# A fused window-attention block on one Trainium2 core: columns and values of two steps in a row, a new order on VectorE, GpSimd and SyncE, and the MLP's turn in two parts

## The chip, the cores and the metric

The kernel runs on one core of one Trainium2 chip. The metric is the device time of one execution in microseconds; the table of the section after next has the runs. Engines: PE (TensorE), DVE (VectorE), ACT (ScalarE), POOL (GpSimd) and SP (SyncE, which issues DMAs here).

## The reference

For eight images of 32 x 32 tokens with 384 channels (12 heads of 32), in float32:

```python
h = layernorm(x, n1_w, n1_b)
win, pad_hw = window_partition(h, 14)            # 9 windows of 14 x 14, padded
q, k, v = win @ qkv_w + qkv_b                    # by head
attn = (q * scale) @ k.T + rel_h + rel_w         # positions from rel_pos_h, rel_pos_w
out = softmax(attn) @ v
x = x + window_unpartition(out @ proj_w + proj_b)
h2 = layernorm(x, n2_w, n2_b)
return x + gelu(h2 @ lin1_w + lin1_b) @ lin2_w + lin2_b
```

## The kernel before

Two stages follow each other, each with its own order written out by hand for every engine; semaphores tie the engines together. Values are split in a high and a low float32r part where a product needs more than one pass, so a product is three matmuls.

**Stage 1, attention.** Three groups of four heads (g = 0, 1, 2) per image, each group as two steps n = 2g and 2g + 1 of two heads. One pass of `first` and `second` on PE does the attention of group (i, g) and, between its parts, all projections of the next group (ni, ng). `first` runs the next group's Q, positions, V and K products in the bank pair `pa` and puts the scores of both steps (`scores`, bank pair `ps`) between them; VectorE takes their maxima (`maxima`). Then come the *columns*: for twelve units u (L329 on) PE computes the scores again, turned, with the maximum already subtracted by a row of Xs, into one of two banks of `pt`; ScalarE takes the exponential into one of four buffers P (`exps`); and for each pair of units s PE multiplies P with V into `po` (`values`, two heads side by side at partitions 0 and 64). The order on PE is: columns of a pair, then values of the pair before, then turns (transposes through the identity) of the positions (`turn_rel`), V (`turn_v`) or, for g = 1 and not in the last image, the next image's normalised x (`turn_x`, scaled by ScalarE in `scale_x` and split by VectorE in `split_h`). Where the text says a boundary, it means the end of `second` and the start of the next `first`.

Operands of scores and columns are placed by DMA in slots z = n % 2: Q (`place_q`) and positions (`place_rel`) into Xs by SP, K (`place_k`) into Ks by POOL. The positions go through DRAM: SP and POOL store them (`keep`, `rest_out`) and read them back shifted (`windows_in`, `rest_in`). The result goes AOraw to AOn (`place_values`, POOL, with the softmax sums to Dn); VectorE takes reciprocals, SP stores them, POOL spreads them over the heads (`spread`, into R), VectorE divides (`divide`), SP stores the heads (`store`). `place_values` of a group's first step waits until `store` of the group before has left AOn. Each queue is in order. Before the change:

- VectorE: Q's low parts, maxima, reciprocals of the group before, maxima, K's low parts, `normalise` (g = 1), `rel_out`, `divide`, `v_tiles`, `split_h` (g = 1), `statistics` (g = 0).
- POOL: `place_k` and `place_values` of the second step, `load_x` (g = 0, twelve DMAs), `rest_out`, rows of maxima, `rest_in`, `spread`, `rstd` (g = 1), `place_k` and `place_values` of a first step.
- SP: `place_q`, `place_rel` of the second step, `keep`, sums, `windows_in`, rows of maxima, `store`, `place_q`, `place_rel` of the next group's first step.

**Stage 2, the MLP.** Sixteen chunks of 512 tokens. Per chunk PE runs lin1 (108 matmuls), then lin2 in twelve blocks of twelve, with the next chunk's projection behind block 1 and its three turns (`turn`, bank pair `pX`) behind block 7. The third turn reuses the bank of the first, so it waits for ScalarE's `scale` of it.

Of the kernel before, what the change touches and what calls it, by code (L numbers as in the profile page):

```python
# [48 lines left out]
LN_AT = (0, 2, 5, 7, 9)  # L49
# [78 lines left out]
def stage1(nc, ctx, dram, t):  # L128
# [33 lines left out]
    Wqkv, RB, ident = t["Wqkv"], t["RB"], t["ident"]  # L162

# [47 lines left out]
    def _(pe):  # L211
# [79 lines left out]
        def scores(i, n, pairs):  # L291
# [3 lines left out]
            for w in pairs:  # L295
                if w == 0:
                    pe.wait_ge(s_q[z], 32 * (3 * i + n // 2 + 1))
                    pe.wait_ge(s_k[z], 64 * (3 * i + n // 2 + 1))
                    pe.wait_ge(s_rel[z], 32 * (3 * i + n // 2 + 1))
# [28 lines left out]
        def columns(i, n, u):  # L328
# [8 lines left out]
            wait(pe, s_exp, 12 * (6 * i + n) + u - 1)  # L337
            bank = pt[:, u % 2]
# [22 lines left out]
        def values(i, n, s):  # L361
# [19 lines left out]
            for k, (rows, vals, p0, at, nq) in enumerate(parts):  # L381
                for e in range(2):
                    p = P[:, (2 * s + e) % 4]
# [6 lines left out]
        def first(i, g, last, uses):  # L390
# [29 lines left out]
            for s in range(NU // 2):  # L420
                columns(i, n, 2 * s)
                columns(i, n, 2 * s + 1)
                if s > 0:
                    values(i, n, s - 1)
                elif more:
                    qkv_part(ni, ng, n, "k1", uses, 2)
                if s == 0:
                    turn_max(i, n + 1, uses)
                if more and s >= 3:
                    turn_rel(ni, ng, s - 3, n + 1, uses)  # L430

        def second(i, g, last, uses):
# [5 lines left out]
            norm = g == 1 and not last  # L438
            for s in range(NU // 2):
                columns(i, n, 2 * s)  # L440
                columns(i, n, 2 * s + 1)
                if s == 0:
                    values(i, n - 1, NU // 2 - 1)
                else:
                    values(i, n, s - 1)
                if more and 1 <= s < 3:
                    for k in range(2 * s - 2, min(2 * s, 3)):
                        turn_v(k, n, uses)
                if norm and s >= 2:
                    for k in range(LN_AT[s - 2], LN_AT[s - 1]):  # L450
                        turn_x(i + 1, k, uses)
            values(i, n, NU // 2 - 1)
# [29 lines left out]
    def _(act):  # L482
# [65 lines left out]
        def exps(i, n, u):  # L548
# [3 lines left out]
            wait(act, s_pv, N + u - 3)  # L552
            p, bank = P[:, u % 4], pt[:, u % 2]
# [55 lines left out]
        def second(i, g, last, uses):  # L609
            n = 2 * g + 1  # L610
            norm = g == 1 and not last
            for u in range(NU):
                exps(i, n, u)
                if u == 1:
                    values_out(i, n - 1, 2)
                if u in (5, 9):
                    values_out(i, n, u // 4 - 1)
                if norm and u >= 5 and u % 2:
                    for k in range(LN_AT[u // 2 - 2], LN_AT[u // 2 - 1]):
                        scale_x(i + 1, k, uses)  # L620
            values_out(i, n, 2)
            pads(6 * i + n + 2)
# [21 lines left out]
    def _(dve):  # L644
# [107 lines left out]
        def group(i, g, first, last, uses):  # L752
# [21 lines left out]
            if more:  # L774
                rel_out(ni, ng, n + 1, uses)
            if g or not first:
                divide(pi, pg)
            if more:
                v_tiles(ni, ng, n + 1, uses)
                if norm:  # L780
                    split_h(i + 1, uses)
# [25 lines left out]
    def _(pool):  # L807
# [45 lines left out]
        def load_x(i):  # L853

            for j in range(NT):
# [3 lines left out]
        def group(i, g, first, last, uses):  # L859
# [7 lines left out]
            if g == 0 and not last:  # L867
                load_x(i + 1)
# [9 lines left out]
            if g == 1 and not last:  # L878
                rstd(i + 1)
# [3 lines left out]
            place_values(i, n)  # L883

# [20 lines left out]
    def _(sp):  # L905
# [40 lines left out]
        def group(i, g, first, last, uses):  # L946
# [15 lines left out]
            if g or not first:  # L962
                store(pi, pg)
            if more:
                q1, r2 = uses(n, "q1"), uses(n + 1, "R2")
                place_q(ni, 2 * ng, ((s_pf[q1[0]], q1[1] + 1),))
                place_rel(ni, 2 * ng, ((s_pf[r2[0]], r2[1] + 1),))

# [122 lines left out]
def stage2(nc, ctx, dram, t):  # L1091
# [56 lines left out]
    def _(pe):  # L1148
# [15 lines left out]
        def turn(c, p):  # L1164

            pe.wait_ge(s_xhat, c + 1)
            for k in range(KB):
# [31 lines left out]
        def chunk(c, p, end):  # L1199
# [5 lines left out]
            if end < 2:  # L1205
                turn(c + 1, 1 - p)
            lin2(c, range(8, FB))
# [4 lines left out]
        turn(0, 0)  # L1212
# [185 lines left out]
def window_attention_block(nc, dram):  # L1398
    with ExitStack() as ctx:
        t = {}  # L1400
        for name, shape, dt in (
# [11 lines left out]
                ("P", [128, 4, 2 * CUT], F32), ("AOraw", [128, 2, TOK], F32), ("AOn", [128, TOK], F32),  # L1413
# [99 lines left out]
```

## Time and profile before

| | us |
|---|---|
| median of 3 runs (lowest, highest) | 2218.38 (2213.4, 2221.44) |
| the profiled execution | 2209.81 |
| its span | 2207.9 |
| PE busy in it | 2043.3 (93%) |
| DVE, ACT, POOL busy | 1135.6, 749.7, 626.6 |

Stage 1 runs to about 1229 us, the MLP's first projection starts at 1257. The profiled execution lies 8.6 us below the median of the runs. A group's start is read from PE's timeline: the first Q matmul (L238) behind the values, at 612.47 and 656.65 for instance. In the timeline rows a run of equal instructions is one row, with the time from its first start to its last end; as matmuls overlap, the difference of two rows' starts tells what the first one costs.

### The profile page before, as it was taken

How to read it: one execution, taken by the hardware profiler on the slowest of the kernel's cores; microseconds unless marked ns; L12 is line 12 of the kernel's file. 1: busy time of each engine (PE TensorE's matmuls, PEld its weight loads, DVE VectorE, ACT ScalarE, POOL GpSimd, SP SyncE). 2: the span in 40 equal slices, each digit the busy share in tenths (PEclk: the TensorE clock that was granted, in tenths of full speed). 3: DMA queues.
4: the chain of work that ended last, by engine and by line, in shares of the span. 5: the costliest groups of instructions: out<-in, count | busy, mean ns of one | idle time of the engine just before them, and what ended most of it. 6: DMA issues, size and time to landing. Idle time of an engine off the chain costs nothing. (4 is left out here: it accounts for less than half of the span.)

```text
span 2207.9 us, 35414 instructions
## 1 busy us (share of the span) xinstructions
PE 2043.3 (93%) x13536; PEld 1728.8 (78%) x13536; DVE 1135.6 (51%) x2326; ACT 749.7 (34%) x1637; POOL 626.6 (28%) x965
## 2 busy tenths in 40 slices
PE   3799999999999999989998479999999999999999
PEld 2577777777777777777776369999999999999998
DVE  5355464564655645646544174555455554455553
ACT  4245454454554544544443221111111111111111
POOL 1432534334344344343332121111111111111110
PEclk9899999999999999999997789999999999999999
DMA  2655767656767566566665321111111111110000
GB/s 84 133 122 139 166 144 153 142 127 157 159 142 160 138 155 135 134 154 147 144 144 127 120 100 44 44 39 33 43 43 43 43 43 43 43 43 27 16 30 29
DMA packets 150988, 216.80 MB, mean 98 GB/s; under 512 B 79544, under 2 KB 110756, under 8 KB 150857
## 3 DMA queue, kind: packets, MB, share of 16 engines
q1 hardware_dynamic: 100728, 132.69, 22.6%
q0 software_dynamic: 50128, 82.34, 17.9%
q8 instruction: 84, 1.38, 0.3%
q14 instruction: 48, 0.39, 0.1%
HBM read 69.64 MB, written 46.79 MB: 53 GB/s over the span
## 5 line engine op out<-in xcount | busy, mean ns | idle before, releaser
L1194 PE MATMUL pY<-W,Hd 128*128 128x384 f32 x2304 | 408.7, 335 | 0.0
L1181 PE MATMUL pH<-h2T,W 128*128 128x512 f32 x1728 | 397.2, 391 | 6.3 <-DVE h2T L1288 6.3
L1194 PEld LDWEIGHTS pY<-W,Hd 128*128 128x128 f32 x2304 | 399.9, 188 | 1.2
L1181 PEld LDWEIGHTS pH<-h2T,W 128*128 128x128 f32 x1728 | 325.7, 189 | 73.9 <-issue 6.7
L238 PE MATMUL pa<-hT,Wqkv 128*128 128x512 f32 x1296 | 373.0, 414 | 2.1 <-DVE hT L679 1.6
L739 DVE TENSOR_REDUCE Mx<-ps 98x2 f32<-98x392 f32 (+2 forms) x576 | 276.7, 522 | 151.8 <-PE ps L307 124.9
L238 PEld LDWEIGHTS pa<-hT,Wqkv 128*128 128x128 f32 x1296 | 231.0, 197 | 40.3 <-issue 5.4
L1230 ACT ACTIVATE GH<-pH,lb 128x512 f32<-128x512 f32 x192 | 132.5, 690 | 376.8 <-PE pH L1181 370.4
L358 PE MATMUL pt<-Xs,Ks 128*98 128x196 f32 (+2 forms) x1920 | 237.0, 266 | 1.1 <-DMA Xs<-M 1.1
L358 PEld LDWEIGHTS pt<-Xs,Ks 128*98 128x98 f32 (+2 forms) x1920 | 201.2, 170 | 31.0 <-ACT P L555 15.6
L555 ACT ACTIVATE P<-pt 98x392 f32<-98x392 f32 x384 | 169.5, 492 | 159.6 <-PE pt L358 157.8
L384 PE MATMUL po<-P,V 98*33 98x196 f32 (+2 forms) x1920 | 194.1, 323 | 0.0
L307 PE MATMUL ps<-Ks,Xs 127*98 127x196 f32 x768 | 127.6, 280 | 53.6 <-DMA Xs<-RT 49.6
L307 PEld LDWEIGHTS ps<-Ks,Xs 127*98 127x98 f32 x768 | 102.8, 179 | 91.3 <-issue 54.0
L1296 DVE CAST Hd<-GH 128x512 fp32r<-128x512 f32 x192 | 102.3, 533 | 137.9 <-ACT GH L1230 137.7
L1334 POOL TENSOR_TENSOR X<-X,pb 128x384 f32<-128x384 f32 x64 | 80.2, 1284 | 312.9 <-DMA X<-in_x 312.9
L1223 ACT ACTIVATE GH<-pX,n2b,n2w 128x512 f32<-128x512 f32 x48 | 35.8, 776 | 362.1 <-PE pX L1172 350.7
L1298 DVE TENSOR_TENSOR Hd<-GH,Hd 128x512 fp32r<-128x512 f32 x192 | 153.9, 801 | 6.6
L1160 PE MATMUL pX<-Wp,A 128*128 128x384 f32 x576 | 105.0, 339 | 29.4 <-DVE A L1256 27.9
L205 POOL DMA_DIRECT2D TS<-positions_rest x192 | 111.4, 602 | 63.4 <-DMA positions_rest<-TS 61.1
L384 PEld LDWEIGHTS po<-P,V 98*33 98x33 f32 (+2 forms) x1920 | 91.1, 110 | 44.3 <-issue 1.1
L1160 PEld LDWEIGHTS pX<-Wp,A 128*128 128x128 f32 x576 | 102.2, 192 | 30.0 <-issue 28.1
(129 smaller groups left out, 2364.1 us busy)
## 6 DMA issues: line engine op xcount, KB each, us to landing
Xs<-Q SPq DMA_DIRECT2D x96, 256.0 KB, 6.3
Ks<-K POOLq DMA_DIRECT2D x96, 256.0 KB, 5.4
Xs<-RT SPq DMA_DIRECT2D x96, 224.0 KB
positions_windows<-TS SPq DMA_DIRECT2D x96, 165.4 KB
Ks<-K POOLq DMA_DIRECT2D x96, 128.0 KB, 6.4
AOn<-AOraw POOLq DMA_DIRECT2D x96, 128.0 KB, 6.8
R<-sums POOLq DMA_DIRECT2D x24, 512.0 KB, 8.0
heads_out<-AOn SPq DMA_DIRECT2D x24, 512.0 KB, 5.5
```

The costliest lines, as they stand in the source:

```text
L205: pool.dma_start(dst, src).then_inc(s_rrp, 16)
L238: mm = pe.matmul(bank[:, :], Wqkv[:, a, k, col], hT[:, b, k, tok], start=(k == 0 and (a, b) == (0, 0)), stop=(k == KB - 1 and a == 1))
L307: mm = pe.matmul(ps[0:HALF, e, 196 * d:196 * d + 196], Qe[:, AT[2 * w + d]:AT[2 * w + d] + HALF], Ke[:, 196 * w:196 * w + 196], start=True ...
L358: mm = pe.matmul(bank[0:rows, at:at + nq], lhs, Xs[:, z, e, q0:q0 + nq], start=a == 0, stop=a == 1)
L384: mm = pe.matmul(bank[64 * e:64 * e + HD + 1, at:at + nq], vals(e), p[0:rows, p0:p0 + nq], start=k == 0 and kind != "own", stop=k == len(p ...
L555: act.activation(p[0:HALF, 0:392], bank[0:HALF, 0:392], ACT.Exp).then_inc(s_exp, 1)
L739: dve.tensor_reduce(dst, src, AX.X, ALU.max).then_inc(s_red, 1)
L1160: mm = pe.matmul(bank[:, 0:DIM], A[:, a, k, 128 * j:128 * j + 128], Wp[:, b, k, :], start=(k == 0 and (a, b) == (0, 0)), stop=(k == G - 1 ...
L1181: mm = pe.matmul(pH[:, m % 2], W1[:, a, k, 128 * m:128 * m + 128], hT[:, b, k], start=(k == 0 and (a, b) == (0, 0)), stop=(k == KB - 1 and ...
L1194: mm = pe.matmul(pY[:, j, 0:DIM], Hd[:, a, m, 128 * j:128 * j + 128], W2[:, b, m], start=(m == 0 and (a, b) == (0, 0)), stop=(m == FB - 1 ...
L1230: act.activation(GF[:, m % 2, :], pH[:, m % 2], ACT.Gelu, bias=t["lb1"][:, m:m + 1]).then_inc(s_gelu, 1)
L1298: dve.tensor_tensor(Hd[:, 1, m], GF[:, m % 2], Hd[:, 0, m].bitcast(F32), ALU.subtract).then_inc(s_gl, 1)
```

## The change

PE does columns of four units, then values of two pairs; columns use the two banks of `pt` and the two of `ps` in turn, P has six buffers. In `first` the values of pair 5 still wait for `second`, where they now stand behind its second pair of columns. Turns stand between values. VectorE divides behind V's tiles. SP places Q and the positions of the next first step before it stores the heads. POOL loads x behind `spread`: the first six tiles at the end of g = 2, two images ahead, the other four (six DMAs) in g = 0; image 1 is loaded whole in the first group. `rstd` moves to the end of g = 0. In the MLP block 8 of lin2 stands between the second and the third turn.

```diff
@@ module @@
-LN_AT = (0, 2, 5, 7, 9)
@@ stage1 @@
+    def columns_bank(u):
+        return (pt if u % 4 < 2 else ps)[:, u % 2]
@@ -293,6 +297,8 @@

             N, z = 6 * i + n, n % 2
             for w in pairs:
+                if w == 0 and z == 0:
+                    wait(pe, s_exp, 12 * N)
                 if w == 0:
@@ -334,8 +340,10 @@
                 pe.wait_ge(s_t1f, min(3 * i + n // 2 + 2, G * B))
             if u == 1:
                 pe.wait_ge(s_mf, 3 * i + n // 2 + 1)
-            wait(pe, s_exp, 12 * (6 * i + n) + u - 1)
-            bank = pt[:, u % 2]
+            if u == 2:
+                pe.wait_ge(s_red, 12 * (6 * i + n + 2 - z))
+            wait(pe, s_exp, 12 * (6 * i + n) + u - 3)
+            bank = columns_bank(u)
@@ -380,7 +388,7 @@
-                    p = P[:, (2 * s + e) % 4]
+                    p = P[:, (2 * s + e) % 6]
@@ -420,14 +428,14 @@
             for s in range(NU // 2):
                 columns(i, n, 2 * s)
                 columns(i, n, 2 * s + 1)
-                if s > 0:
-                    values(i, n, s - 1)
-                elif more:
-                    qkv_part(ni, ng, n, "k1", uses, 2)
                 if s == 0:
+                    if more:
+                        qkv_part(ni, ng, n, "k1", uses, 2)
                     turn_max(i, n + 1, uses)
-                if more and s >= 3:
-                    turn_rel(ni, ng, s - 3, n + 1, uses)
+                for v in {1: (0,), 3: (1, 2), 5: (3, 4)}.get(s, ()):
+                    values(i, n, v)
+                    if more and v >= 2:
+                        turn_rel(ni, ng, v - 2, n + 1, uses)

         def second(i, g, last, uses):

@@ -436,20 +444,35 @@
             ni, ng = next_group(i, g)
             more = g < G - 1 or not last
             norm = g == 1 and not last
+            def turns(vs, xs):
+                if more:
+                    for k in vs:
+                        turn_v(k, n, uses)
+                if norm:
+                    for k in xs:
+                        turn_x(i + 1, k, uses)
+
             for s in range(NU // 2):
                 columns(i, n, 2 * s)
                 columns(i, n, 2 * s + 1)
-                if s == 0:
+                if s == 1:
                     values(i, n - 1, NU // 2 - 1)
-                else:
-                    values(i, n, s - 1)
-                if more and 1 <= s < 3:
-                    for k in range(2 * s - 2, min(2 * s, 3)):
-                        turn_v(k, n, uses)
-                if norm and s >= 2:
-                    for k in range(LN_AT[s - 2], LN_AT[s - 1]):
-                        turn_x(i + 1, k, uses)
-            values(i, n, NU // 2 - 1)
+                    values(i, n, 0)
+                    turns((0,), ())
+                if s == 3:
+                    turns((1,), ())
+                    values(i, n, 1)
+                    turns((2,), (0,))
+                    values(i, n, 2)
+                    turns((), (1,))
+                if s == 4:
+                    turns((), (2,))
+                if s == 5:
+                    turns((), (3,))
+                    for v in (3, 4, 5):
+                        values(i, n, v)
+                        turns((), (v + 1,))
+            turns((), (7, 8))
@@ -549,8 +572,8 @@
             kind, e, w = UNITS[u]
             N = 12 * (6 * i + n)
             act.wait_ge(s_st, N + u + 1)
-            wait(act, s_pv, N + u - 3)
-            p, bank = P[:, u % 4], pt[:, u % 2]
+            wait(act, s_pv, N + u - 5)
+            p, bank = P[:, u % 6], columns_bank(u)
@@ -609,16 +632,24 @@
         def second(i, g, last, uses):
             n = 2 * g + 1
             norm = g == 1 and not last
+            scaled = {7: (0, 1), 9: (2,), 11: (3, 4)}
             for u in range(NU):
                 exps(i, n, u)
-                if u == 1:
+                if u == 3:
                     values_out(i, n - 1, 2)
-                if u in (5, 9):
-                    values_out(i, n, u // 4 - 1)
-                if norm and u >= 5 and u % 2:
-                    for k in range(LN_AT[u // 2 - 2], LN_AT[u // 2 - 1]):
+                if u == 7:
+                    values_out(i, n, 0)
+                if norm:
+                    for k in scaled.get(u, ()):
                         scale_x(i + 1, k, uses)
+            values_out(i, n, 1)
+            if norm:
+                for k in (5, 6):
+                    scale_x(i + 1, k, uses)
             values_out(i, n, 2)
+            if norm:
+                for k in (7, 8):
+                    scale_x(i + 1, k, uses)
             pads(6 * i + n + 2)

         def image(i, last):
@@ -773,12 +804,12 @@
                 normalise(i + 1)
             if more:
                 rel_out(ni, ng, n + 1, uses)
+            if more:
+                v_tiles(ni, ng, n + 1, uses)
             if g or not first:
                 divide(pi, pg)
-            if more:
-                v_tiles(ni, ng, n + 1, uses)
-                if norm:
-                    split_h(i + 1, uses)
+            if norm:
+                split_h(i + 1, uses)
             if g == 0 and not last:
                 statistics(i + 1)

@@ -850,9 +881,9 @@
-        def load_x(i):
-
-            for j in range(NT):
+        def load_x(i, tiles):
+
+            for j in tiles:
@@ -864,8 +895,6 @@
             place_k(i, n + 1, ())
             if g or not first:
                 place_values(pi, 2 * pg + 1)
-            if g == 0 and not last:
-                load_x(i + 1)
             if more:
                 rest_out(ni, ng, uses(n, "T4"))
             waits(pool, (s_mf, 3 * i + g + 1))
@@ -875,12 +904,17 @@
                 rest_in(pool, ng)
             if g or not first:
                 spread(pi, pg, *([(s_rr, 48 * (3 * ni + ng + 1))] if more else []))
-            if g == 1 and not last:
-                rstd(i + 1)
+            if g == 0 and not last:
+                load_x(i + 1, range(NT) if first else range(6, NT))
+            if g == G - 1 and i + 2 < B:
+                waits(pool, (s_ht, 9 * (i + 2)))
+                load_x(i + 2, range(6))
             if more:
                 k1 = uses(n, "k1")
                 place_k(ni, 2 * ng, ((s_pf[k1[0]], k1[1] + 1),))
             place_values(i, n)
+            if g == 0 and not last:
+                rstd(i + 1)
@@ -959,12 +993,12 @@
                 windows_in(sp, ng)
             evacuated(uses(n + 1, "M"))
             max_rows(sp, n + 1)
-            if g or not first:
-                store(pi, pg)
             if more:
                 q1, r2 = uses(n, "q1"), uses(n + 1, "R2")
                 place_q(ni, 2 * ng, ((s_pf[q1[0]], q1[1] + 1),))
                 place_rel(ni, 2 * ng, ((s_pf[r2[0]], r2[1] + 1),))
+            if g or not first:
+                store(pi, pg)
@@ -1161,10 +1195,11 @@
-        def turn(c, p):
-
-            pe.wait_ge(s_xhat, c + 1)
-            for k in range(KB):
+        def turn(c, p, ks):
+
+            if ks[0] == 0:
+                pe.wait_ge(s_xhat, c + 1)
+            for k in ks:
                 bank = pX[:, (7 * p + CT + k) % 2]
                 if k == 2:
                     pe.wait_ge(s_hf, KB * c + 1)
@@ -1203,13 +1238,16 @@
                 project(c + 1, 1 - p)
             lin2(c, range(2, 8))
             if end < 2:
-                turn(c + 1, 1 - p)
-            lin2(c, range(8, FB))
+                turn(c + 1, 1 - p, range(2))
+            lin2(c, range(8, 9))
+            if end < 2:
+                turn(c + 1, 1 - p, range(2, KB))
+            lin2(c, range(9, FB))
-        turn(0, 0)
+        turn(0, 0, range(KB))
@@ window_attention_block @@
-                ("P", [128, 4, 2 * CUT], F32), ...
+                ("P", [128, 6, 2 * CUT], F32), ...
```

## Rows read from the trace of the kernel before

**Rows 1.** Windows: start:end, length, busy PE, PEld, DVE, ACT, POOL; granted clock; DMA share; GB/s

```profile
612.50:656.70 44.20, 44.02 (x355) 34.71 (x355) 21.95 (x48) 21.73 (x55) 14.80 (x27) 1.00 0.63 142
656.70:706.10 49.40, 45.56 (x356) 36.04 (x354) 25.78 (x60) 21.57 (x54) 21.38 (x39) 0.97 0.71 155
...
945.80:997.90 52.10, 46.39 (x358) 36.70 (x355) 25.80 (x60) 21.57 (x54) 21.29 (x39) 0.93 0.68 148
...
674.80:678.30 3.50, 3.23 (x13) 2.88 (x14) 1.62 (x4) 0.00 (x0) 0.00 (x0) 0.53 0.78 253
```

**Rows 2.** TensorE's waits: engine, line, releaser, us in total, times, longest

```profile
PE ps L307 <- DMA Xs<-RT: 49.6, 18, 11.0
...
PE pX L1172 <- ACT GH L1223: 7.4, 15, 0.5
...
PE pa L287 <- DVE RT L722: 6.1, 7, 1.2
```

**Rows 3.** TensorE in order of time, one group (start, us, what, count)

```profile
633.80 0.89 PE L358 MATMUL pt<-Xs,Ks 128*98 128x196 f32 x8
634.53 0.88 PE L238 MATMUL pa<-hT,Wqkv 128*128 128x512 f32 x3
...
636.96 0.98 PE L358 MATMUL pt<-Xs,Ks 128*98 128x196 f32 x8
637.87 0.86 PE L384 MATMUL po<-P,V 98*33 98x196 f32 x8
638.66 0.97 PE L358 MATMUL pt<-Xs,Ks 128*98 128x196 f32 x8
...
675.07 0.95 PE L307 MATMUL ps<-Ks,Xs 127*98 127x196 f32 x4 [3.35 <-DMA Xs<-RT]
```

**Rows 4.** POOL in order of time, around the group start at 656.65

```profile
654.59 1.01 POOL L838 DMA_DIRECT2D AOn<-AOraw  x2 [7.97 <-issue]
...
656.28 0.56 POOL L850 DMA_DIRECT2D Ks<-K  x1
...
660.01 7.17 POOL L857 DMA_DIRECT2D X<-in_x  x12
```

**Rows 5.** TensorE in order of time, end of a g = 1 group

```profile
611.31 0.64 PE L227 MATMUL pa<-ident,X 112*128 112x112 f32 x4
611.88 0.61 PE L384 MATMUL po<-P,V 112*33 112x112 f32 x8
```

**Rows 6.** TensorE in order of time, the MLP's turn

```profile
1507.50 1.03 PE L1172 MATMUL pX<-ident,XH 128*128 128x128 f32 x8
1509.04 0.66 PE L1172 MATMUL pX<-ident,XH 128*128 128x128 f32 x4 [0.51 <-ACT GH L1223]
```

**Rows 7.** VectorE in order of time, around the same group start

```profile
646.34 1.23 DVE L750 TENSOR_TENSOR AOn<-AOn,R 128x1024 f32<-128x1024 f32 x1 [0.28 <-DMA R<-sums]
...
651.06 0.61 DVE L697 COPY V<-pa 112x64 f32<-112x64 f32 x4 [0.83 <-PE pa L274]
...
672.29 0.35 DVE L745 RECIPROCAL Dr<-Dn 128x32 f32<-128x32 f32 x1 [2.94 <-DMA Dn<-AOraw]
```

**Rows 8.** SP's DMA issues in order of time, first group and one boundary

```profile
69.18 5.44 SPq L927 DMA_DIRECT2D Xs<-RT  x2
...
647.60 0.41 SPq L944 DMA_DIRECT2D heads_out<-AOn  x1
```

**Rows 9.** Page, part 6: DMA issues with KB each and median us to landing

```profile
heads_out<-AOn SPq DMA_DIRECT2D x24, 512.0 KB, 5.5
```

**Rows 10.** DMA from 657 to 672: queues (packets, MB, share), issues to landing

```profile
q0 software_dynamic: 853, 1.83, 68.4%
q1 hardware_dynamic: 291, 0.95, 33.5%
...
Ks<-K POOLq DMA_DIRECT2D x2, 128.0 KB, 9.4
...
Dn<-AOraw POOLq DMA_DIRECT2D x1, 8.0 KB, 12.9
```

More of the change, by code:

```diff
@@ L1412, in window_attention_block @@
                 ("Mx", [128, 2, 20], F32), ("M2", [20, 128], F32R),
-                ("P", [128, 4, 2 * CUT], F32), ("AOraw", [128, 2, TOK], F32), ("AOn", [128, TOK], F32),
+                ("P", [128, 6, 2 * CUT], F32), ("AOraw", [128, 2, TOK], F32), ("AOn", [128, TOK], F32),
                 ("Dn", [128, 32], F32), ("Dr", [128, 32], F32), ("R", [128, TOK], F32)):
```

## The prediction, made before the change was run

> **What bounds the kernel now.** I read four views, in this order: the page, busy time by windows cut at the group starts, TensorE's waits, and the timelines of TensorE, SP, POOL and VectorE around one group boundary. "A group" is one pass of `first` and `second`; its start is the first Q matmul of the next group's projections.
>
> The span is 2207.9 us of a profiled execution of 2209.81 us. The windows show what the reader should see first: a group with g = 2 takes 44.2 us and TensorE is busy in 44.0 of them, while a group with g = 0 holds the same number of matmuls, give or take two, and takes 49.4 to 52.1 [rows 1]. So TensorE sets the pace, and g = 0 loses 5 to 8 us per image to something else. The waits name it: scores wait for the positions' rows of Xs, 49.6 us in 18 places [rows 2]. One stands in the timeline: in the group that starts at 656.65 the second step's scores begin at 675.07 after 3.35 us of waiting [rows 3], 18.4 us after the start, so without the wait they would begin at about +15. Right behind that wait the granted clock is 0.53 over 3.5 us, the 1.2 GHz level [rows 1], so some 1.7 us more are lost. The cause stands on POOL: twelve loads of x are issued in 7.17 us from 660.01 [rows 4], while both DMA queues are full.
>
> **Part by part, stage 1.** *Columns and values of two steps in a row.* TensorE's timeline prices a change of kind. A pair of columns with no values beside it takes 0.73 us (633.80 to 634.53); between values it takes 0.91 (636.96 to 637.87). Values between columns take 0.79 (637.87 to 638.66); inside, four pairs of matmuls start within 0.86 minus the last one's 0.33, so a step is 0.18 and four are about 0.71 [rows 3]. A columns-values-columns round trip therefore costs 0.18 + 0.08, say 0.28 with the first step being the longer one. `first` merges values 1 and 2 (one trip, 0.28). Values 3 and 4 keep a turn between them: four transposes ahead of values take 0.57 (611.31 to 611.88) [rows 5], where four undisturbed ones take 4 x 0.109 = 0.44 (eight start within 1.03 - 0.27) [rows 6]; this 0.13 plus the slower start of the values eats the 0.18 saved on the columns, so nothing. `second` merges the old last values with values 0, and 3 with 4 and 5: two trips, 0.56. Its values 1 and 2 get turns ahead of them; a turn behind columns is not shown by a row of this stretch, its cost lies between 0 and the 0.13 of the nearest kind, and I take 0.1 as loss. Sum per group 0.28 + 0.56 - 0.1 = 0.74; 16 groups without normalisation give **-11.8**, and the last group, which has no turns, five trips, **-1.4**. ScalarE could take this back, since four columns now run before their exponentials are needed; it is busy 21.7 of 44.2 us [rows 1] and four banks and six P buffers replace two and four, so I cost that at nothing; if the cover fails, these 13 us are gone.
>
> The trip's price is that of entering and leaving the values, which use two halves of the array side by side. The Trainium skill, "TensorEngine Tiling (Array Packing)", Key Properties, says that changing the tiling mode drains TensorE. The rows agree (0.18 on columns with values beside them). By that rule alone one would count entries into values, 11 before and 8 after, and get 3 x 0.28 = 0.84 per group, 1.6 us more in all than I take; it also speaks against the turns now put between values.
>
> *The seven normalising groups (g = 1).* The rstd moves from g = 1 to the end of g = 0, so `normalise` no longer starts behind POOL's waits and the turn of the positions stops waiting for VectorE: 6.1 us in 7 places [rows 2], 0.87 each. `second` puts x's turns between values: one trip saved, the rest even; with `first` about 0.4. The last three x turns now stand behind all values and right in front of the next Q, which needs their split: I set this new wait (0 to 1 us) against the waits among x's turns that go. 7 x 1.27 = **-8.9**.
>
> *Division behind V's tiles, the store behind Q and rel.* At the boundary before 656.65 the order was: division at 646.34, V's copies until 651.67 [rows 7], store at 647.60, and Q and rel behind it on SP [rows 8], values placed at 654.59 once the store had left AOn, the second step's K at 656.28 [rows 4]. Afterwards Q and rel go as soon as the first step's columns and the positions are done, about 3 us earlier. Nobody waits for that directly: TensorE's first scores mostly found them landed. Division ends at V's copies (turns 2 of V now after four more columns) plus 1.23, by my estimate 2.5 us before the group's start instead of 9.1. What is queued behind: the store on SP; on POOL `place_values` of the first step, behind it K of the second step, behind it the other `place_values` whose sums VectorE's reciprocal waits for, and behind that the maxima. A store takes 5.5 us to land in the median [rows 9], so values are placed at about +3, K issued from about +4.5 and Dn at about +8, where K stood at -0.4 and Dn at +2.7. That is 5 us later for transfers that must land by about +15. Against it: Q and rel of the second step no longer share with them, and the sum of bytes is the same. Between 657 and 672 both queues moved 1.83 + 0.95 MB in 15 us [rows 10], 0.19 MB/us; from -13 on I count 5.0 MB (K 768, Q 512, rel 448 and values 264 KB, each twice, the store 512, the tables 530), 26 us, so the last lands at about +13 to +15. I take 0.5 us of new wait at 21 boundaries (bounds 0 and 2.3): **+10.5**.
>
> *x in halves.* None of the twelve loads stays ahead of the tables at a group's start. Both halves go behind `spread`, in the middle of a group where the queues are thin: six tiles at the end of g = 2, four tiles (six loads) in g = 0, and in the first image all at g = 0. The six groups with g = 0 and x loads take 50.2, 49.8, 49.5, 49.4, 50.1 and 52.1 us (the shortest and the longest stand in rows 2), 35.9 more than six of 44.2: **-35.9**. The delay they hand on shows as further waits: of the 49.6 us, 11.0 are one wait in the very first group [rows 2] and six of 3.3 to 5.5 are those just counted; of the remaining 15 us I give back **-10**, the rest belongs to the last image. The first group's wait ends at 85.79; its rel goes to SP's queue at 69.18 [rows 8] with 1.57 MB of x beside it, issued by POOL in the 7 us from 66. Without them K and Q of two steps (2.05 MB, 11 us from 61 on) and rel (0.45 MB, 2.4) are ahead, so rel lands at about 75 to 76: **-10** (bounds 0 and 11). POOL pays the moved issues (3.5 us) where it idles; K of the next group is queued behind them and wanted 17 us later.
>
> **MLP turn in two parts.** The third transposed block waits for ScalarE's first evacuation: it starts at 1509.04, where eight undisturbed steps of 0.109 would end at 1508.37 [rows 6], 0.67 lost; the wait view shows 15 such waits [rows 2]. The change puts twelve matmuls there. Next lin1 stands behind three blocks and wants one evacuation and one split more: that is covered. 15 x 0.67 = **-10.0**.
>
> Sum: -11.8 - 1.4 - 8.9 + 10.5 - 35.9 - 10 - 10 - 10.0 = -77.5. Against the profiled execution: 2132.3; the median of the runs shown, 2218.38, lies 8.6 above that execution, so **2141 us** for the median.
>
> **Rivals.** *(a) The queues share by turns and POOL's transfers come last.* In one stretch [rows 10] the software queue had 853 packets, the hardware queue 291. Should the two get equal turns, SP's rel would land early and POOL's K and Dn be the last: Dn issued at +8 with the 9.4 us of a K there [rows 10] would land at +17.4, 2.3 us late, at the 14 steady boundaries into g = 0 and g = 1 (into g = 2 the store goes earlier): 14 x 2.3 = 32 in place of the 10.5: 2163. The Trainium skill, "DMA: Bandwidth & Descriptors", Queues, rings and completion order, says that each DMA engine takes queue rows in turn, a packet at a time. The counts [rows 10] don't show equal turns, so I keep it a rival.
>
> *(b) Slower.* AOn is not free: the store lands late, K and Dn follow it, VectorE's reciprocal blocks the maxima and TensorE's scores stop. For it: VectorE already waited 2.94 us for Dn at 672.29 [rows 7], and that Dn took 12.9 us [rows 10]. Dn at +8 plus 12.9 is +21, 6 us late, and the clock falls as before (1.7 us) [rows 1]: 22 boundaries x 7.7 = 169. Without any boundary wait the gains are 77.5 + 10.5 = 88, so it would be 2218 - 88 + 169 = 2299; it decides from a mean of 4 us per boundary, clock included. Against it: 12.9 was with 1.57 MB of x beside it, which is gone from there.
>
> *(c) Nothing new waits.* 2218 - 88 = 2130.
>
> *(d) No gain in stage 1.* Waits move, and only the MLP's 10 and some switches remain, eaten by 0.5 us at boundaries: about 2212 to 2218.
>
> **How the numbers follow.** Forecast 0.58, (a) 0.18, (c) 0.14, (d) 0.04, (b) 0.06. The range takes in (c) with the runs' spread below it (2213.4 against a median of 2218.38) and x's own waits, and (a) with twice its price: 2118 to 2186. Differences within 0.3% (6.7 us) can't be told from none in this kernel. Faster by more: 0.90; within: 0.04; slower: 0.06.
>
> **What would show it.** Right: g = 0 groups at 44 to 45 us with a clock of 1.00; the first group's wait nearly gone; runs of sixteen columns matmuls; no ScalarE wait in front of the MLP's third turn; the positions' wait for VectorE gone. Wrong: TensorE's scores waiting for Ks, or VectorE's reciprocal for Dn, by 2 us and more; exponentials ending the columns' idle time; Q waiting for hT behind a g = 1 group.

## The result, and the profile after

| | before | after |
|---|---|---|
| median of 4 runs each, side by side (lowest to highest of after) | 2217.77 us | 2198.05 us (2194.33 to 2202.74) |
| ratio, 95% interval | | 0.991 (0.989 to 0.994) |
| profiled execution, its span | 2209.81, 2207.9 us | 2199.61, 2197.6 us |

Faster by 0.9%, some 20 us, where 77 were forecast: outside the range of 2118 to 2186.

Cutting both traces at the group starts (differences of the first Q matmuls) shows in which groups the time went. Columns: the first group; the six g = 0 groups that load x; the seven g = 1 groups that normalise; the seven g = 2 groups ahead of the last image's; groups 0 and 1 of the last image; from the MLP's first lin1 matmul to its last lin2 matmul. All in us.

| kernel | first | g = 0 | g = 1 | g = 2 | last image | MLP |
|---|---|---|---|---|---|---|
| before | 68.4 | 301.3 | 356.1 | 309.2 | 91.8 | 918.4 |
| after | 59.1 | 306.2 | 369.9 | 302.5 | 87.8 | 908.9 |

The other columns gained about what they should; the groups that start behind a load of x, g = 0 and g = 1, lost. The windows of three groups of after and of one stretch behind a stall (columns as in [rows 1]):

```profile
465.50:508.70 43.20, 43.00 (x354) 34.53 (x354) 22.02 (x48) 21.04 (x53) 17.00 (x31) 1.00 0.67 132
508.70:559.10 50.40, 44.83 (x356) 36.09 (x354) 21.10 (x44) 21.09 (x54) 19.66 (x35) 0.93 0.68 147
559.10:613.80 54.70, 49.54 (x386) 39.11 (x384) 35.96 (x90) 26.14 (x65) 21.15 (x36) 0.94 0.65 149
...
517.80:521.00 3.20, 3.10 (x13) 2.79 (x14) 1.09 (x3) 0.69 (x1) 3.20 (x7) 0.50 0.74 154
```

A g = 2 group has come from 44.2 to 43.2 us, and TensorE is busy in 43.0 of it. The g = 0 group behind it takes 50.4 as ever, and the g = 1 group 54.7. TensorE's waits of after tell what changed (columns as in [rows 2]):

```profile
PE ps L313 <- DMA Ks<-K: 37.3, 7, 6.5
...
PE ps L313 <- issue: 9.3, 6, 2.3
PE ps L313 <- DVE Mx L770: 8.1, 12, 1.8
...
PE pa L268 <- DVE Q L741: 7.0, 7, 1.8
...
PE ps L313 <- DMA Xs<-RT: 5.2, 3, 2.8
...
PE pa L291 <- DVE RT L753: 0.9, 1, 0.9
```

The positions' 49.6 us of [rows 2] are down to 5.2 and VectorE's 6.1 to 0.9, as forecast; ScalarE's 7.4 in the MLP is gone. In their place the scores wait 37.3 us for Ks; 33.2 of it are six waits of 4.5 to 6.5 us, one in each of the six g = 0 groups. The g = 1 groups lose in another way: VectorE's statistics at the end of g = 0 now wait for the second half of x (none of its waits in the kernel before is for x there), and Q's low parts stand behind the statistics (the 7.0 us above). From VectorE's waits:

```profile
DVE ST L684 <- DMA X<-in_x: 21.9, 6, 5.3
```

POOL in order of time, at the boundary before 508.7:

```profile
490.96 0.68 POOL L856 DMA_DIRECT2D R<-sums  x1 [2.53 <-DMA TS<-positions_windows]
491.63 3.53 POOL L888 DMA_DIRECT2D X<-in_x  x6
495.90 0.55 POOL L881 DMA_DIRECT2D Ks<-K  x1 [0.74 <-PE ps L366]
...
497.49 0.57 POOL L882 DMA_DIRECT2D Ks<-K  x1
517.52 1.01 POOL L869 DMA_DIRECT2D AOn<-AOraw  x2 [19.46 <-issue]
```

and TensorE behind it:

```profile
508.74 3.78 PE L242 MATMUL pa<-hT,Wqkv 128*128 128x512 f32 x15
517.90 0.95 PE L313 MATMUL ps<-Ks,Xs 127*98 127x196 f32 x4 [5.39 <-DMA Ks<-K]
```

K of the first step is issued at 495.90 to 497.49, behind six loads of x, and TensorE gets it at 517.90, some 20 us later; it stands still for 5.4 us, and the granted clock is 0.50 (1.2 GHz) in the 3.2 us after that. The traffic from 495.5 to 518 says why it took so long (DMA view: packets, MB, share of 16 engines; issues with KB each and median us to landing):

```profile
q1 hardware_dynamic: 831, 2.37, 46.9%
q0 software_dynamic: 835, 1.81, 45.7%
...
Ks<-K POOLq DMA_DIRECT2D x2, 256.0 KB, 12.2
heads_out<-AOn SPq DMA_DIRECT2D x1, 512.0 KB, 11.0
Ks<-K POOLq DMA_DIRECT2D x2, 128.0 KB, 15.8
```

The software queue, POOL's, moves 1.81 MB in 22.5 us, 0.080 MB/us. R (512 KB), six loads of x (147 KB each) and K (768 KB) are 2.21 MB, 27.5 us at that rate; from 490.96, when R is issued, to 518, where the wait ends, it is 27. The six loads are 0.90 MB of it: by an estimate from the same rate, K would be there 11 us earlier without them, at about 507, ahead of the 512.5 at which TensorE stops. In the kernel before, the window from 500 to 506 holds the same K without x, and the store:

```profile
Ks<-K POOLq DMA_DIRECT2D x2, 256.0 KB, 4.3
heads_out<-AOn SPq DMA_DIRECT2D x1, 512.0 KB, 5.0
Ks<-K POOLq DMA_DIRECT2D x2, 128.0 KB, 4.9
```

The MLP's turn, against [rows 6]:

```profile
1505.45 1.03 PE L1207 MATMUL pX<-ident,XH 128*128 128x128 f32 x8
1506.24 2.35 PE L1229 MATMUL pY<-W,Hd 128*128 128x384 f32 x12
1508.43 0.60 PE L1207 MATMUL pX<-ident,XH 128*128 128x128 f32 x4
```

Block 8 fills the gap, and the third turn waits for nothing.

### The profile page after: what moved, and what is told of

Its sections match the earlier page's. It is cut to its first block and busy times, and to the rows that moved or that the text cites. A ratio compares the mean times of both kernels' runs of the same rounds, so it can differ in the third digit from the quotient of the medians.

```text
span 2197.6 us, 35459 instructions
## 1 busy us (share of the span) xinstructions
PE 2029.3 (92%) x13536; PEld 1732.9 (79%) x13536; DVE 1139.0 (52%) x2326; ACT 740.1 (34%) x1637; POOL 625.6 (28%) x965
## 3 DMA queue, kind: packets, MB, share of 16 engines
q0 software_dynamic: 50128, 82.34, 18.7%
## 5 line engine op out<-in xcount | busy, mean ns | idle before, releaser
L313 PE MATMUL ps<-Ks,Xs 127*98 127x196 f32 x768 | 129.9, 280 | 62.8 <-DMA Ks<-K 37.3
L392 PE MATMUL po<-P,V 98*33 98x196 f32 (+2 forms) x1920 | 184.7, 322 | 0.0
L869 POOL DMA_DIRECT2D AOn<-AOraw x96 | 50.0, 545 | 367.7 <-issue 264.6
L366 PE MATMUL ps<-Xs,Ks 128*98 128x196 f32 (+2 forms) x1152 | 134.6, 260 | 0.0
L578 ACT ACTIVATE P<-pt 98x392 f32<-98x392 f32 x192 | 85.0, 494 | 135.2 <-PE pt L366 135.2
L366 PEld LDWEIGHTS ps<-Xs,Ks 128*98 128x98 f32 (+2 forms) x1152 | 122.5, 171 | 3.2
```

Of the source, the lines that this page charges most:

```text
L313: mm = pe.matmul(ps[0:HALF, e, 196 * d:196 * d + 196], Qe[:, AT[2 * w + d]:AT[2 * w + d] + HALF], Ke[:, 196 * w:196 * w + 196], start=True ...
L366: mm = pe.matmul(bank[0:rows, at:at + nq], lhs, Xs[:, z, e, q0:q0 + nq], start=a == 0, stop=a == 1)
L392: mm = pe.matmul(bank[64 * e:64 * e + HD + 1, at:at + nq], vals(e), p[0:rows, p0:p0 + nq], start=k == 0 and kind != "own", stop=k == len(p ...
L578: act.activation(p[0:HALF, 0:392], bank[0:HALF, 0:392], ACT.Exp).then_inc(s_exp, 1)
```

## The experiments

Theory 1: the loads of x in front of K in POOL's queue are the loss. Theory 2: the late division and store block the boundaries, whatever x does. Theory 3: x's bytes cost at that place in any order. Each kernel is timed beside the kernel before, whose median was 2214 to 2216.

**x whole again at the old place,** in front of `rest_out`, and no halves behind `spread`.

```diff
+            if g == 0 and not last:
+                load_x(i + 1, range(NT))
             if more:
                 rest_out(ni, ng, uses(n, "T4"))
...
-            if g == 0 and not last:
-                load_x(i + 1, range(NT) if first else range(6, NT))
-            if g == G - 1 and i + 2 < B:
-                waits(pool, (s_ht, 9 * (i + 2)))
-                load_x(i + 2, range(6))
```

> The changed kernel, but with x of the next image loaded whole in g = 0, where the kernel before has it (behind place_values of the second step). Theory 1 (the x halves stand ahead of the first step's K in POOL's queue, and beside the sums for R): the K waits of some 5.6 us at the starts of g = 0 and g = 1 go from g = 0 altogether, g = 1 groups return to about 51, g = 0 groups keep the old 49 to 52 since twelve loads are back in front of the tables, the first group is back near 68: about 2185 (2175 to 2195). Theory 2 (the late store alone spoils the boundaries, whatever x does): g = 1 groups stay at 53 and more, g = 0 groups get longer than before, 52 and more: 2200 or above.

2176.7 us, ratio 0.981 (0.976 to 0.986): 0.010 below the change's ratio. Groups: first 68.1, g = 0 296.8, g = 1 351.7. The halves, as placed, lost some 22 us net although they won 9 in the first group. Theory 1 holds; g = 0 keeps most of its old cost, though now as waits for the maxima's rows (13.6 us in 5 places) and the maxima (7.0 us in 4 places; the view's 14.0 in 13 hold the other groups too).

**K in front of the halves.**

```diff
+            if more:
+                k1 = uses(n, "k1")
+                place_k(ni, 2 * ng, ((s_pf[k1[0]], k1[1] + 1),))
             if g == 0 and not last:
                 load_x(i + 1, range(NT) if first else range(6, NT))
...
-            if more:
-                k1 = uses(n, "k1")
-                place_k(ni, 2 * ng, ((s_pf[k1[0]], k1[1] + 1),))
```

> The changed kernel with one move: the x halves stand behind place_k of the next first step in POOL's queue instead of in front of it; the bytes in flight at that place stay the same. Theory 1 with queue order as the cause: K of the first step lands on time (the 37.3 us of scores waiting for Ks shrink to under 10), the sums for R still run beside x: about 2160 (2145 to 2175). Theory 2 (late store): 2190 to 2200, since the store's place is the same. Theory 3 (x's bytes at that place, in any order): the values and the second K come behind x now, so the waits move on by one step and the time stays within 10 us of 2198.

2229.8 us, ratio 1.006 (1.003 to 1.009): slower, which none of the theories had expected. TensorE's waits, then VectorE in order of time at the start of a g = 1 group:

```profile
PE pa L268 <- DVE Q L741: 43.6, 8, 11.5
...
PE ps L313 <- DMA Xs<-RT: 25.3, 15, 4.2
PE ps L313 <- issue: 14.8, 6, 3.7
...
PE ps L313 <- DMA Ks<-K: 3.5, 1, 3.5
```

```profile
588.28 4.70 DVE L684 BATCH_NORM_STATS2 ST<-X 98x6 f32<-98x384 f32 x10 [9.21 <-DMA X<-in_x]
...
593.71 0.72 DVE L741 SCALAR_TENSOR_TENSOR Q<-pa,qkvb,Q 128x512 fp32r<-128x512 f32 x1
```

With the same bytes in flight the wait for K falls from 37.3 to 3.5, so K's place in its queue made that wait. The six g = 0 groups gain next to nothing from it (304.7 us against 306.2): their first scores now wait for the positions (11.7 of the 25.3 us) and their second step's scores stop once each (the 14.8 us, for which the profile names no releaser). There the waits moved on, as theory 3 has it. In front of g = 1 the second half of x is later still: the statistics at the end of g = 0 wait 9.2 us for it here, with Q's low parts behind them on VectorE. TensorE's waits for these grow from 7.0 to 43.6 us, and the g = 1 groups by 36.3, to 406.2. The halves stand between two deadlines there, and neither order meets both.

**x on SP,** between the sums and the read of the tables.

```diff
                 sums_out(pi, pg)
+            if g == 0 and not first and not last:
+                load_x(i + 1, range(6, NT))
+            if g == G - 1 and i + 2 < B:
+                load_x(i + 2, range(6))
             if more:
                 sp.wait_ge(s_tw, 64 * (3 * ni + ng + 1))
                 windows_in(sp, ng)
...
```

> The changed kernel with the x halves of images 2 to 7 on SP, between the sums and the read of the tables, some 25 us before the boundary; image 1 stays on POOL. Theory 1: K, the sums for R and the store find thin queues, the K waits go, boundaries into g = 0 and g = 1 look like those of the last image (43 to 45 us): 2141 + 5 for the first image = about 2146 (2130 to 2160). Theory 2 (late store): g = 0 and g = 1 groups stay over 49: 2190 and more.

2189.1 us, ratio 0.987 (0.981 to 0.992). The waits for K in the g = 0 groups are gone here too, and five of the six come to 44, but 2146 was expected: the g = 2 groups now take 339.6 us in place of 302.5. The tables are read behind x in SP's queue, and TensorE's turn of the positions (L291) stops in six of these seven groups, 13.9 us in all. For one of the six the profile names the tables; for the others it names no releaser, so that they wait for the tables too is inferred from the order on SP. One such stop is of 2.32 us, from 488.91 to 491.23; the windows of ten us around it:

```profile
480.00:490.00 10.00, 8.87 (x77) 7.02 (x76) 3.99 (x9) 5.28 (x12) 2.99 (x6) 1.00 0.62 151
490.00:500.00 10.00, 8.77 (x49) 6.73 (x50) 2.36 (x5) 3.17 (x9) 2.84 (x5) 0.55 0.45 87
```

**No x.** The kernel leaves out the loads of images 2 to 7, so their statistics run on old data; image 1's load is kept.

> The changed kernel without the x loads of images 2 to 7 (left out: those loads; the statistics then run on old data). It shows stage 1 without any x traffic. Theory 1: as the run with x on SP or up to 10 us faster, 2130 to 2150. Theory 2: 2190 and more. Theory 3 (bytes of x anywhere): this run alone is fast, the one with x on SP is not.

2145.5 us, ratio 0.967 (0.963 to 0.971). Theory 2 falls for g = 0: with the same late store and division, and no x, the six groups take 262.5 us, some 44 each. But g = 1 groups still take 362.7 together, more than before (356.1): a second loss sits there.

**x behind `rest_out`, alone and with `rstd`.** Both halves move to where POOL idles after the second step's operands; in the second kernel `rstd` also moves from the end of g = 0 to that place in g = 1.

```diff
                 rest_out(ni, ng, uses(n, "T4"))
+            if g == 0 and not last:
+                load_x(i + 1, range(NT) if first else range(6, NT))
+            if g == G - 1 and i + 2 < B:
+                waits(pool, (s_ht, 9 * (i + 2)))
+                load_x(i + 2, range(6))
...
```

```diff
+            if g == 1 and not last:
+                rstd(i + 1)
...
             place_values(i, n)
-            if g == 0 and not last:
-                rstd(i + 1)
```

> The changed kernel with the x halves (and image 1's twelve loads) behind rest_out on POOL, some 11 us after a group's start: behind everything that the second step needs, a whole phase ahead of the first step's K. If the place of x in POOL's queue, next to R and K, is the cause and x's bytes are not: g = 0 and g = 2 groups at 43 to 45, boundaries into g = 1 as in the run without x (49 to 54, from something else): 2145 to 2160. If x's bytes cost wherever they go (as the loads on SP did, 2189): tables or maxima's rows come late, 2175 and more.

> As the run with x behind rest_out, and rstd moved from the end of g = 0 to behind rest_out in g = 1. Theory 4: rstd at the end of g = 0 waits for the statistics on VectorE and holds back K and the values of the second step behind it on POOL (K issued at +6.7 after a g = 1 start, +3.1 where there is no rstd), which costs 2 to 6 us, clock included, in seven g = 1 groups: 20 to 30 us faster than the run with x alone, 2115 to 2135. Rival: g = 1 groups are long because of the late store and division in front of K and Dn: within 7 us of the run with x alone.

2150.3 us, ratio 0.970 (0.967 to 0.972), and 2134.2 us, ratio 0.963 (0.959 to 0.968). x's bytes are nearly free at that place: g = 0 264.2, 1.7 us more than without x, and the first group 61.9, 3.5 more. The g = 1 groups stay at 364.3 until `rstd` moves, then take 339.0. POOL at a g = 1 start (534.8) with `rstd` at the end of g = 0:

```profile
541.32 1.02 POOL L869 DMA_DIRECT2D AOn<-AOraw  x2 [17.22 <-issue]
542.31 0.72 POOL L870 DMA_DIRECT2D Dn<-AOraw  x1
543.03 0.24 POOL L841 TENSOR_TENSOR VE<-MV,eps 128x10 f32<-128x10 f32 x1
543.35 1.98 POOL L843 TENSOR_TENSOR RS<-VE,minus_half 128x10 f32<-128x10 f32 x1
545.30 0.60 POOL L881 DMA_DIRECT2D Ks<-K  x1
```

`rstd` is 2.2 us on POOL, in front of K and the values of the second step; the group shown is the one where the values before it (AOn) go out latest too, 6.5 us behind the start. Over the seven normalising groups this K goes out 3.8 to 10.5 us behind the start with `rstd` there, and 3.2 to 5.9 without it (in the first one ahead of the start). Windows of a g = 2, a g = 0 and a g = 1 group of the second kernel:

```profile
716.70:759.90 43.20, 43.00 (x354) 34.54 (x354) 22.03 (x48) 21.06 (x53) 17.10 (x31) 1.00 0.69 155
759.90:803.30 43.40, 43.21 (x356) 34.62 (x354) 23.52 (x51) 21.00 (x54) 19.73 (x35) 1.00 0.73 167
803.30:851.20 47.90, 46.81 (x387) 37.19 (x385) 33.45 (x84) 26.03 (x64) 20.97 (x36) 1.00 0.68 153
```

All three kinds now run with TensorE nearly full at the full clock; the g = 1 group's 47.9 holds some 32 more matmuls than its neighbours.

**`rstd` alone at its old place,** in the changed kernel.

```diff
                 spread(pi, pg, *([(s_rr, 48 * (3 * ni + ng + 1))] if more else []))
+            if g == 1 and not last:
+                rstd(i + 1)
...
-            if g == 0 and not last:
-                rstd(i + 1)
```

> The changed kernel with rstd alone back at its old place (g = 1, behind spread). Theory 4: the second step's K goes out 2 to 3 us earlier in seven groups with g = 1; g = 0 groups and the waits for the first step's K stay: 2178 to 2190. Rival: the wait of the positions for VectorE returns (0.9 us, seven times) and nothing is won: 2198 to 2206.

2194.6 us, ratio 0.991 (0.988 to 0.994), which can't be told from the change itself. As long as K of the first step is late, the gain does not show.

**TensorE's and ScalarE's part alone,** the orders on VectorE, POOL and SP as before: division ahead of V's tiles, store ahead of Q and rel, x whole in front of `rest_out`, `rstd` in g = 1.

```diff
+            if g or not first:
+                divide(pi, pg)
             if more:
                 v_tiles(ni, ng, n + 1, uses)
-            if g or not first:
-                divide(pi, pg)
...
+            if g or not first:
+                store(pi, pg)
             if more:
                 q1, r2 = uses(n, "q1"), uses(n + 1, "R2")
...
-            if g or not first:
-                store(pi, pg)
...
```

> The changed kernel with the orders on VectorE, POOL and SP as before (division ahead of V's tiles, store ahead of Q and rel, x whole at the start of g = 0, rstd in g = 1): TensorE's and ScalarE's part alone, columns and values of two steps and the MLP turn. By the forecast's ledger: 11.8 + 1.4 for changes of kind, 7 x 0.4 for the normalising groups, 10 for the MLP: 26 below the kernel before, 2190 (2185 to 2196). Rival (the longer runs of columns make ScalarE or the boundary late): 2205 and more.

2203.9 us, ratio 0.993 (0.990 to 0.996): 12 us faster than before, of which the MLP has 10.7 (907.7). So stage 1 gains almost nothing from the columns and values alone: the scores still wait 45.8 us in 17 places for positions, and VectorE's division, which stands ahead of V's tiles, waits for R:

```profile
513.11 1.23 DVE L781 TENSOR_TENSOR AOn<-AOn,R 128x1024 f32<-128x1024 f32 x1 [5.06 <-DMA R<-sums]
```

The store, Q and rel are queued behind it on SP. TensorE's V turns wait for V's copies behind the division (5.2 us in 6 places). What TensorE saves inside a group it waits at the boundary.

**The reorder with x out of the way.** From the 2134 kernel: division and store back as before (the two hunks of the diff above), then the store alone (the second of them).

> The run with x and rstd moved (2134), with the division back ahead of V's tiles and the store back ahead of Q and rel: the price of that reorder with x out of the way. The forecast charged the reorder 10.5 us of new waits: then this run is faster, about 2124. Theory 5: Q and rel of the first step are what TensorE waits for first, so the reorder saves; undone, rel lands at +4 to +6 where the scores want it at +3.6, half clock behind it: 2150 to 2170.

> The run with x and rstd moved (2134), with the store alone back ahead of Q and rel on SP; the division stays behind V's tiles. Theory 5: Q and rel now stand behind a store that waits for the late division until about -2.8, so they land at +5 to +7 and the scores stall 2 to 3 us, clock besides, at twenty boundaries: 2180 and more. Rival (nobody waits for Q and rel directly, as the forecast had it): 2128 to 2140.

2155.0 us, ratio 0.972 (0.970 to 0.975), and 2236.6 us, ratio 1.010 (1.007 to 1.013). The reorder is worth 21 us, and half of it is worse than none. TensorE's waits for positions and for V's copies, which stand behind the division again, in the first:

```profile
PE ps L313 <- DMA Xs<-RT: 26.5, 13, 4.2
...
PE pa L278 <- DVE V L724: 7.9, 6, 2.4
```

Its waits for positions in the second, nearly all at the first step's scores:

```profile
PE ps L313 <- DMA Xs<-RT: 91.4, 25, 9.8
```

**x whole behind `rest_out`.**

```diff
             if g == 0 and not last:
-                load_x(i + 1, range(NT) if first else range(6, NT))
-            if g == G - 1 and i + 2 < B:
-                waits(pool, (s_ht, 9 * (i + 2)))
-                load_x(i + 2, range(6))
+                load_x(i + 1, range(NT))
```

> The run with x and rstd moved (2134), with all twelve loads of x behind rest_out in g = 0 in place of two halves. If the place alone decides: 2130 to 2145. If halves are needed: twelve issues hold POOL until +19, the maxima's rows and the tables come 4 us later and the columns of the second step wait 1 to 3 us in six groups, clock besides: 2148 to 2165.

2171.4 us, ratio 0.981 (0.978 to 0.984): 37 us over the halves at the same place, 303.0 against 267.9 in g = 0. The maxima's rows stand behind the twelve loads:

```profile
PE pt L366 <- DMA Xs<-M: 29.6, 7, 5.6
```

So halving pays at this place; both size and place decide.

**The reciprocal behind two pairs of maxima,** on the 2134 kernel.

```diff
+            maxima(i, n + 1, range(0, 2))
             if g or not first:
                 reciprocals(pi, pg)
-            maxima(i, n + 1, range(0, 5))
+            maxima(i, n + 1, range(2, 5))
```

> The run with x and rstd moved (2134), with VectorE's reciprocal behind two pairs of the second step's maxima, so that a late Dn does not stop them. Theory: four groups there lose 1 to 4 us to that; 2122 to 2131. Rival: the sums, R, the division and the store come 3 us later and the boundaries pay: 2134 to 2150.

2125.2 us, ratio 0.961 (0.958 to 0.963). The wait of scores for maxima falls from 8.1 us in 11 places to 1.8 in 5:

```profile
PE ps L313 <- DVE Mx L770: 1.8, 5, 0.6
```

VectorE's own waits for Dn fall from 59.8 us in 17 places to 17.6 in 2. The gain over the 2134 kernel, 9 us, is not clear of noise: the intervals of the two ratios overlap. This kernel beats both that the case began with: it is 4.0% below the kernel before. Groups by kernel, as in the first table:

| kernel | first | g = 0 | g = 1 | g = 2 | last image |
|---|---|---|---|---|---|
| x whole, old place | 68.1 | 296.8 | 351.7 | 302.6 | 87.4 |
| K in front of x | 60.7 | 304.7 | 406.2 | 302.4 | 87.0 |
| x on SP | 58.2 | 272.3 | 366.6 | 339.6 | 87.7 |
| no x | 58.4 | 262.5 | 362.7 | 302.5 | 88.4 |
| x behind rest_out | 61.9 | 264.2 | 364.3 | 302.9 | 87.6 |
| and rstd | 60.6 | 267.9 | 339.0 | 304.8 | 89.1 |
| and reciprocal | 58.1 | 262.2 | 339.9 | 304.7 | 88.0 |
| x, rstd moved, reorder undone | 59.8 | 265.2 | 350.0 | 315.9 | 100.5 |
| orders undone (x whole) | 67.5 | 298.6 | 362.6 | 313.9 | 96.1 |

## Why the prediction missed

*The step that failed* is "POOL pays the moved issues (3.5 us) where it idles; K of the next group is queued behind them and wanted 17 us later". It named the queue and the deadline, and then took the deadline for cover. It never asked how long the queue ahead of K would take: 2.21 MB at 0.080 MB/us are 27.5 us. The forecast had 0.19 MB/us for both queues together [rows 10] and used that for whichever transfer it looked at; its count of the bytes from -13 on has neither R nor the x that it put there, and the queues are not "thin" where it put them (92.6% of the engines' time from 495.5 to 518). The trace of the kernel before has one queue's part at the same place; its DMA view from 500.3 to 522.8 gives the software queue 0.097 MB/us of 0.19:

```profile
q0 software_dynamic: 750, 2.19, 51.5%
q1 hardware_dynamic: 747, 2.09, 39.3%
```

So the **-35.9** for x and the **-10** for handed-on waits turned into +4.9 in the six g = 0 groups and a part of the +13.8 in the g = 1 groups, where the statistics wait for x: without x these are 7.2 us shorter (362.7). What came is the sign that the prediction itself set, scores waiting for Ks by 2 us and more. The size was about right: with x behind `rest_out` and `rstd` moved, g = 0 gives 301.3 - 267.9 = 33 us, with the reciprocal moved 39; the ledger's share for these groups was 35.9 and their changes of kind, 40. The kernel built was not the one where the gain could be had.

*The second failure* is the sentence on `rstd`, "so `normalise` no longer starts behind POOL's waits": it counted what the move frees (6.1 us of waits, down to 0.9 as said), not what the move stands in front of. At its new place it delays K and the values of the second step; taking it from there is worth 16 us (2150.3 to 2134.2) once x is out of the way. The **-8.9** for g = 1 became a loss, and with both causes gone these groups are 17 us below before (356.1 to 339.0).

*The boundaries, +10.5.* The division, store, Q and rel were booked as a cost of 0.5 us at 21 boundaries, with "Nobody waits for that directly" for Q and rel. The sign was wrong: undoing the reorder costs 21 us, because TensorE's scores do wait for rel (26.5 us in 13 places), once the rest of the boundary is short, and its V turns for V's copies (7.9 us in 6). In the last image, with no x, the two groups take 87.8 against 91.8, twice what their changes of kind give (2 x 0.96, by the g = 2 groups).

*Changes of kind, -11.8 and -1.4.* A g = 2 group is 0.96 us shorter (7 groups, 309.2 to 302.5) against 0.74: right, slightly undersized. But the gain comes through only with the reorder (315.9 us without it, x out of the way), which the ledger had treated as independent. The -1.4 doesn't show: the last group takes 39.8 us from its first scores to its last values in both kernels, with 4.1 us of waiting for K in the second and 4.3 for positions in the first.

*The first group, -10:* 9.3. *The MLP, -10.0:* 918.4 to 908.9, 9.5. Both right.

*Two readings of the prediction are off without weight:* the shortest and the longest g = 0 group stand in [rows 1], not [rows 2], and its matmul counts differ by up to three from those of g = 2, not two.

*Rivals.* (a) put its lateness at POOL's K and Dn of the second step, by equal turns of the two queues. The equal turns are there: 831 and 835 packets while both are full, and 750 and 747 in the kernel before. By the Trainium skill, "DMA: Bandwidth & Descriptors", Queues, rings and completion order, each engine serves queue rows in turn, a packet at a time; here the trace agrees, and [rows 10], a stretch in which the two were not equally full, was the wrong one to judge it by. The rival's place was off, though: the transfer that came last was the first step's K, behind x. (b)'s chain (late store, late values, late Dn, blocked maxima) does run at these boundaries, but x and, in front of g = 1, `rstd` start it; without x the same order gives 2145, with x and `rstd` moved 2134. (d), no gain in stage 1, is nearest to the total and has the wrong reason: gains of 9.3, 6.7 and 4.0 us there were eaten by 18.7 of losses.

What stays open: with `rstd` at the end of g = 0, the g = 1 groups take less with x at the old place (351.7 us) than without x (362.7). The traces point to the nearer cause. Without x, the second step's K goes out 6.2 to 6.7 us behind the start in the six groups behind the first, which take 49.1 to 54.6; with x at the old place it goes out at 4.9 to 5.5 in four of the six, which take 48.0 to 51.2, and at 6.5 and 6.6 in the two that take 52.3 and 53.7. Why it goes out earlier there was not followed.

## To carry to other kernels

When a step is moved in a queue, price the whole queue ahead of each transfer behind it, in bytes over the rate that this queue gets while the other one is full, and set that against the time at which the transfer is wanted; "wanted 17 us later" is no cover for a queue that takes 22 (495.9 to 518). Move large loads to just behind the last urgent transfer of a phase, not to just ahead of the first one of the next, and halve them where even there something follows (37 us here). Look past what a move frees to what it now stands in front of, for small computations (2.2 us of `rstd`) as for DMAs, and don't price parts of a change as independent when one shortens the work that hides the other's transfers.

## What was not expected of the hardware

While both were full, the two queues got equal numbers of packets (831 and 835 in 22.5 us), and the software queue got 0.080 MB/us where I had reckoned with 0.19. A stall of 2.32 us was followed by ten us at a granted clock of 0.55, 1.2 GHz for nearly all of it, with TensorE busy in 8.8 of them; that group took 50.1 us where its like take 43.2 in the change, so the wait cost 7 us, three times its own length.
